# Layer 0 a whole tile ahead, set products on GpSimd, and another order of the first loads in an eight-core interaction kernel

**Profile.** How to read it: one execution, slowest core, us unless ns; L and a number is a source line. 1 busy time by engine, 2 the same in 40 slices (tenths; PEclk the granted TensorE clock), 3 DMA queues, 4 the chain that set the end, 5 groups by cost and what they waited for, 6 DMA issues and landing times.

```text
span 318.6 us, 2826 instructions; the slowest of 8 cores (313.0 to 318.6 us)
## 1 busy us (share of the span) xinstructions
PE 267.9 (84%) x888; PEld 165.4 (52%) x888; DVE 225.4 (71%) x131; ACT 188.5 (59%) x203; POOL 239.2 (75%) x82
## 2 busy tenths in 40 slices
PE   0008699899759989999999997999999999999985
PEld 0003254546345656565656564565656566565574
DVE  0005792979099795969686899979696969696971
ACT  1001763677085675849494948586767767676632
POOL 5773089499358999999979759798888888886510
PEclk9999699999959999999999999999999999999999
DMA  3898799899905999939593921899948678000000
GB/s 97 177 225 178 154 235 223 173 222 242 207 2 125 204 243 231 216 82 214 137 206 97 214 52 26 198 223 219 212 98 174 147 177 208 1 0 0 0 2 0
DMA packets 22640, 46.52 MB, mean 146 GB/s; under 512 B 13377, under 2 KB 13906, under 8 KB 18658
## 3 DMA queue, kind: packets, MB, share of 16 engines
q1 hardware_dynamic: 20050, 42.81, 60.9%
q10 hardware_dynamic: 1552, 2.50, 3.2%
q0 software_dynamic: 1024, 1.05, 2.0%
HBM read 43.06 MB, written 2.10 MB: 142 GB/s over the span
## 4 chain that ended last, share of the span: by engine, by line
PE 42%; POOL 18%; issue 18%; ACT 10%; DVE 5%; DMA 4%; SPq 2%; ACTq 0%; DVEq 0%; POOLq 0%
POOL zl L258 16%; PE y L666 12%; PE y L642 12%; PE y L659 10%; ACT zh L417 7%; PE y L672 6%; ACT left L400 3%; POOL rows L249 2%; DVE z L563 2%; DMA xhigh<-x_rows 2%; DMA z<-in_w 1%; DVE zp L556 1%; SPq L285 1%; DVE zl L569 1%; PE y L651 1%
## 5 line engine op out<-in xcount | busy, mean ns | idle before, releaser
L258 POOL TENSOR_TENSOR zl<-z,zh 128x2048 fp32r<-128x2048 f32 x45 | 207.8, 4623 | 55.0 <-ACT zh L417 54.6
L563 DVE TENSOR_TENSOR z<-left,xrot 128x2048 f32<-128x2048 f32 x48 | 109.2, 2278 | 0.0
L417 ACT ACTIVATE zh<-z 128x2048 fp32r<-128x2048 f32 x48 | 91.7, 1911 | 19.1 <-DVE z L563 18.8
L666 PE MATMUL y<-zh,w1h 128*128 128x512 f32 x192 | 78.5, 409 | 13.8 <-ACT zh L417 13.8
L400 ACT ACTIVATE left<-y,cols 32x512 f32<-32x512 f32 (+1 forms) x96 | 62.3, 649 | 41.1 <-PE y L651 24.6
L642 PE MATMUL y<-z,w 128*128 128x512 f32 x128 | 60.4, 617 | 25.1 <-issue 25.1
L666 PE MATMUL y<-zh,w1l 128*128 128x512 f32 x192 | 76.2, 397 | 0.0
L659 PE MATMUL y<-zp,w1p 128*128 128x512 f32 x128 | 60.6, 618 | 6.5 <-DVE zp L556 6.5
L556 DVE TENSOR_TENSOR zp<-left,xrot 128x2048 f32<-128x2048 f32 (+1 forms) x17 | 36.7, 2163 | 40.1 <-issue 38.7
L672 PE MATMUL y<-zl,w1h 128*128 128x512 f32 x192 | 57.3, 422 | 0.2 <-POOL zl L258 0.2
L666 PEld LDWEIGHTS y<-zh,w1h 128*128 128x128 f32 x192 | 36.8, 191 | 28.7 <-ACT zh L417 20.9
(11 more groups left out here) (38 smaller groups left out, 61.9 us busy)
## 6 DMA issues: line engine op xcount, KB each, us to landing
xrot<-x_rows SPq DMA_DIRECT2D x124, 256.0 KB
xoth<-x_rows SPq DMA_DIRECT2D x60, 64.0 KB
x_rows<-rows SPq DMA_DIRECT2D x30, 64.0 KB, 8.4
xrot<-x_rows SPq DMA_DIRECT2D x8, 128.0 KB
z<-in_w ACTq DMA_DIRECT2D x1, 768.0 KB
zps<-zqh SPq DMA_DIRECT2D x12, 64.0 KB, 8.2
z<-in_w ACTq DMA_DIRECT2D x1, 640.0 KB
xlow<-x_rows SPq DMA_DIRECT2D x9, 64.0 KB, 7.3
```

The source lines that it names most:

```text
L258: nc.gpsimd.tensor_tensor(zl[:, i, :, :], z[:, i, :, :], zh[:, i, :, :].bitcast(F32), ALU.subtract).then_inc(z_low[i], 1)
L417: nc.scalar.activation(zh[:, i, :, :], z[:, i, :, :], ACT.Copy).then_inc(z_high[i], 1)
L563: nc.vector.tensor_tensor(z[:, i, :, :], hidden, x, ALU.mult).then_inc(z_made[i], 1)
L666: mm = nc.tensor.matmul(y1[:, t % 2, :], w[:, i, j, :], zh[:, i, j, :], start=False, stop=False)
```

**Old kernel.**

| what | us |
|---|---|
| median of 3 runs (320.58 to 321.98) | 321.96 |
| profiled execution | 320.46 |
| its span, slowest core | 318.6 |
| PE busy | 267.9 (84%) |
| GpSimd busy | 239.2 (75%) |
| VectorE busy | 225.4 (71%) |
| ScalarE busy | 188.5 (59%) |

**Task.**

```python
# 32 embeddings per sample, then a compressed interaction network
e = jnp.stack([tbl_0[ids[:, 0]], ..., tbl_31[ids[:, 31]]], axis=1)        # (1024, 32, 64)
hidden = e; finals = []
for i, (w, b) in enumerate(zip([w0, w1], [b0, b1])):                      # w0 (128, 32*32), w1 (128, 64*32)
    z = jnp.einsum('bhd,bfd->bhfd', hidden, e).reshape(B, hidden.shape[1] * 32, 64)
    y = jax.nn.relu(jnp.einsum('bcd,oc->bod', z, w) + b[None, :, None])
    if i == 0: hidden, direct = y[:, :64], y[:, 64:]
    else:      direct = y
    finals.append(direct)
z = jnp.concatenate(finals, axis=1).sum(-1)                               # (1024, 192)
h = jnp.concatenate([z, dense_ctx], axis=1)
h = jnp.maximum(h @ W_top1 + b_top1, 0); h = jnp.maximum(h @ W_top2 + b_top2, 0)
return h @ W_top3
```

**Change tried.** In TensorE's order layer 0 of tile t + 1 stands at the head of tile t (in tile 0, behind the first split unit); hidden rows are read out behind the third rounding, into one buffer instead of two. The products and low parts of the two sets, and `za` of tiles 2 and 3, go from VectorE to GpSimd, and the third subtraction of tile 14 too; the set is loaded ahead of the tile's x rows. x rows of tile 0 are loaded from two queues, most weights are issued behind tile 0's write and come in parts, 12 gathers instead of 10 stand ahead of the loop. TensorE multiplies zeros, 8 times ahead of the first layer 0 and 3 times behind it. Cut to its core:

```diff
+ALONE_EARLY = 2
-EARLY_GATHERS = 10
+EARLY_GATHERS = 12
+WARM_BEFORE, WARM_BETWEEN = 8, 3
...
-        za = sb("za", [P, N])
+        za = sb("za", [P, 2, N])
...
-        left = ps("left", [P, 2, LEFTS, N])
-        topA = left[:, :, :, :].rearrange("p s l n -> p (s l) n")
+        topA = ps("topA", [P, 2 * LEFTS, N])
+        left = topA[:, 0:LEFTS, :]
...
# GpSimd
+            pool.wait_ge(alone_made, ALONE_EARLY)
             for t in range(TILES):
+                if t in SET_AT:
+                    products_set(SET_AT.index(t))
                 low1(0, t)
                 if t + EARLY_GATHERS < TILES:
                     gather(t + EARLY_GATHERS, 0)
+                if t in SET_AT:
+                    low_set(SET_AT.index(t))
                 if t < LAST:
                     low1(1, t)
                 if t + EARLY_GATHERS < TILES:
                     gather(t + EARLY_GATHERS, 1)
-                if t < LAST - 1:
+                if t == 0:
+                    products_alone_late()
+                if t < LAST:
                     low1(2, t)
...
# SyncE's queue
             sp.wait_ge(x_written[0], 32)
-            load_start(0)
-            load_start(1)
-            load_x(0, [1])
+            load_other(sp, 0, LOWER)
+            load_start(sp, 0, LOWER)
+            load_start(sp, 1, LOWER)
+            load_alone(sp, 0)
+            load_x(sp, 0, [1], LOWER)
...
+                if t + 1 in SET_AT:
...
+                    load_set(k)
                 n = t // PAIR_TILES + 1
...
                     load_other(sp, u)
-                    sp.wait_ge(z_made[NSPLIT - 1], t + 1)
-                    load_x(u, range(2))
-                if t + 1 in SET_AT:
...
-                    load_set(k)
+                    sp.wait_ge(plain_made, 2 * (t + 1))
+                    sp.wait_ge(z_made[1], t + 1)
+                    load_x(sp, u, [0])
+                    sp.wait_ge(z_made[0], t + 1)
+                    sp.wait_ge(z_made[2], t + 1)
+                    load_x(sp, u, [1])
...
# ScalarE
             act.wait_ge(gathered[0], 16 * GATHERS)
+            write_x(act, 0, 1)
+            act.dma_start(w0_st, w0_stacks).then_inc(w0_stack_in, 16)
             act.dma_start(w1p[:], w1_blocks[:, 0, :, :]).then_inc(w1p_in, 16)
+            act.dma_start(w1s[:, 0, :, :], w1_blocks[:, 1, :, :]).then_inc(w1_in[0], 16)
             act.dma_start(cols[:], columns).then_inc(cols_in, 16)
-            act.dma_start(w1s, w1_blocks[:, 1:, :, :]).then_inc(w1_in, 16)
             act.wait_ge(x_written[0], 32)
-            load_other(act, 0)
-            load_alone(act, 0)
+            load_other(act, 0, UPPER)
+            load_start(act, 0, UPPER)
+            load_start(act, 1, UPPER)
+            load_x(act, 0, [1], UPPER)
+            act.dma_start(w1s[:, 1:, :, :], w1_blocks[:, 2:, :, :]).then_inc(w1_in[1], 16)
+            round_weights(slice(0, 1))
...
             place_other(0)
...
             for t in range(TILES):
                 round1(0, t)
-                if t:
-                    last_out(t - 1)
+                if t == 0:
+                    place_other(1)
+                elif t + 2 < TILES:
+                    place_other(t + 2)
                 if t in SET_AT:
                     round_set(SET_AT.index(t))
                 round1(1, t)
-                if t == 0:
-                    place_other(1)
-                elif t + 1 < TILES:
-                    hidden_out(t + 1, 0)
                 round1(2, t)
                 if t + 1 < TILES:
-                    if t == 0:
-                        hidden_out(t + 1, 0)
+                    hidden_out(t + 1, 0)
+                    direct_out(t + 1)
                     hidden_out(t + 1, 1)
-                    direct_out(t + 1)
-                if t + 2 < TILES:
-                    place_other(t + 2)
+                if t == 0:
+                    place_other(2)
+                if t:
+                    last_out(t - 1)
...
# VectorE
+            for t in range(1, TILES):
+                if t + 1 < TILES:
+                    products0(t + 1)
+                sum_direct(t)
+                products1(0, t)
+                if t > 1:
+                    sum_last(t - 2)
+                products_plain(t, 1)
                 products1(1, t)
+                products1(2, t)
...
# TensorE
+            pe.wait_ge(zeros_made, 1)
+            pe.wait_ge(x_written[0], 32)
+            keep_warm(WARM_BEFORE)
             pe.wait_ge(w0_folded, 2)
             layer0(0)
-            keep_warm(WARM_BETWEEN, w0)
+            keep_warm(WARM_BETWEEN)
             pe.wait_ge(w1p_in, 16)
...
             for t in range(TILES):
...
+                if t and t + 1 < TILES:
+                    layer0(t + 1)
                 layer1_plain(t)
                 if t:
                     layer1_low(2, t - 1)
...
                 layer1_high(0, t)
                 if t == 0:
-                    layer1_high(1, t)
-                    layer1_high(2, t)
...
-                if t + 1 < TILES:
-                    layer0(t + 1)
+                    layer0(1)
+                layer1_low(0, t)
...
+                layer1_high(1, t)
+                layer1_high(2, t)
...
                 layer1_low(1, t)
             layer1_low(2, LAST)
```

More of the change, by code:

```diff
@@ L58 @@
 KINDS = FIRST_KINDS + PAIR_TILES
-WARM_BEFORE, WARM_BETWEEN = 0, 0
 def build(nc, ids, table, w0_pairs, w0_stacks, w1_blocks, W_top1, W_top2, columns, dense, out):
@@ L141, in build @@
         cols_in = sem("cols_in")
-        w1_in = sem("w1_in")
+        w1_in = [sem(f"w1_in{i}") for i in range(2)]
         w1p_in = sem("w1p_in")
@@ L147, in build @@
         stack_folded = sem("stack_folded")
+        zeros_made = sem("zeros_made")
         wp_high = sem("wp_high")
@@ L158, in build @@
         alone_made = sem("alone_made")
+        alone_late_made = sem("alone_late_made")
         set_in = sem("set_in")
@@ L189, in build @@
         LEFT_PARTS = (2, 4)
+        LOWER, UPPER = range(GROUPS // 2), range(GROUPS // 2, GROUPS)
         LAST = TILES - 1
@@ L216, in second_loads, with load_x, load_start @@
             return (t // X_SLOTS + 1) * X_LOADS
+        def load_x(eng, t, halves, groups=range(GROUPS)):
+            s = t % X_SLOTS
+            for h in halves:
+                for g in groups:
+                    src = x_rows(t, RIGHTS * g + UNIT * h, [[N, FIELDS], [1, UNIT * N]])
+                    eng.dma_start(
+                        xrot[FIELDS * g:FIELDS * (g + 1), s, UNIT * h:UNIT * (h + 1), :].rearrange("p j n -> p (j n)"),
+                        src).then_inc((x_second_in if h else x_first_in)[s], 16)
+        def load_start(eng, h, groups):
+            n = UNIT // 2
+            for g in groups:
+                src = x_rows(0, RIGHTS * g + n * h, [[N, FIELDS], [1, n * N]])
+                eng.dma_start(xrot[FIELDS * g:FIELDS * (g + 1), 0, n * h:n * (h + 1), :].rearrange("p j n -> p (j n)"),
+                              src).then_inc(x_start_in[h], 16)
         def load_alone(eng, t):
@@ L228, in write_x, with load_other @@
             eng.dma_start(dst, rows[:, t, :, :]).then_inc(x_written[t], 16)
-        def load_other(eng, t):
-            for g in range(GROUPS):
+        def load_other(eng, t, groups=range(GROUPS)):
+            for g in groups:
                 eng.dma_start(xoth[FIELDS * g:FIELDS * (g + 1), t % OTHER_SLOTS, :],
@@ L259, in low1, with products_alone_late, products_set, low_set @@
                                         ALU.subtract).then_inc(z_low[i], 1)
+            def products_alone_late():
+                for t in range(ALONE):
+                    pool.wait_ge(alone_in[t], 32)
+                nc.gpsimd.tensor_tensor(za[:, 1, :], xlow[:], xhigh[:], ALU.mult).then_inc(alone_late_made, 1)
+            def products_set(k):
+                pool.wait_ge(set_in, 32 * set_pairs_before(k + 1))
+                if k:
+                    pool.wait_ge(set_high, k)
+                    pool.wait_ge(set_low, k)
+                mine = slice(0, PAIR_ROWS * len(SETS[k]))
+                nc.gpsimd.tensor_tensor(zq[mine, :], xlow[mine, :], xhigh[mine, :], ALU.mult).then_inc(set_made, 1)
+            def low_set(k):
+                pool.wait_ge(set_high, k + 1)
+                if k:
+                    for s in range(STACK_SLOTS):
+                        used = [n for n in range(SETS[0][0], SETS[k][0]) if n % STACK_SLOTS == s]
+                        pool.wait_ge(stack_in[s], len(used) * STACK_LOADS)
+                mine = slice(0, PAIR_ROWS * len(SETS[k]))
+                nc.gpsimd.tensor_tensor(zql[mine, :], zq[mine, :], zqh[mine, :].bitcast(F32),
+                                        ALU.subtract).then_inc(set_low, 1)
             for t in range(EARLY_GATHERS):
@@ L277, in _ @@
             sp.dma_start(id_base[:], ids).then_inc(ids_in, 16)
[L279 to L295, removed]
             def load_set(k):
@@ L319, in _ @@
             write_x(sp, 0, 0)
-            write_x(sp, 0, 1)
```

(161 more changed lines are left out.)

**Forecast.** Four bounds: TensorE nearly the limit in the middle, VectorE's wait for the set in tile 2, the start, and GpSimd against the gains. 322 - 8 - 10 - 8 - 2 + 3 = 297 us; taken as 296 us, range 288 to 304 us.

**Effect.** Run time went down by 5.0%.

The changed kernel takes 305.67 us (304.6 to 305.7) against 321.4 us (now over four executions): 0.950 of the time before, with an interval of 0.946 to 0.954. It is 16 us faster; 26 us were forecast, and the time lies 1.7 us above the forecast's range of 288 to 304 us. Executions in which the cores of one die ran at a lower granted clock are left out of the ranges and ratios here. The profiled execution took 304.63 us; its slowest core is core 3, with a span of 302.7 us (before also core 3, 318.6 us).

A forecast was written before the change was run, and what follows sets the result against it.

The forecast's parts named there:

- About 0.6 us from each of some 13 tiles, 8 us: Middle tiles: layer 0 a tile ahead takes the next tile's hidden rows off the path to the third rounding, saving 8 us.
- The sets on GpSimd and loaded earlier, 10 us: Tiles 2 and 8: VectorE no longer stops for the set's load, 8.5 us in tile 2, saving 10 us.
- The start, 8 us: Start: warm matmuls give about 6 us, earlier x rows perhaps 3 us; 8 us after the cost of the zeros.
- GpSimd holds tiles 0 to 3, 3 us back: Tiles 0 to 3: GpSimd's subtractions and gathers, 15.8 us a tile, exceed TensorE's 15.6 us; 3 us given back.
- The tail, 2 us: Tail: GpSimd takes one subtraction that VectorE did, gaining 2 us.
- One left buffer ties VectorE and ScalarE into a loop of over 17 us: Every tile: strongest way to a slower end, over 17 us instead of 15, near 325 us; slower by over 0.5%: 0.03.

**Why the prediction missed its range.**

**Main cause.** The gain is layer 0 a whole tile ahead, together with the orders of ScalarE and VectorE that need it. With layer 0 alone put back behind the first split unit the kernel took 376.3 us against 305.7 us, with 20.3 us a tile against 15.3 us. With the sets put back on VectorE it stayed at 305.5 us, without the zeros at 305.5 us, and with the first loads in their old order at about 307 us; none of these carries the gain. The 376.3 us are more than the 321.4 us of the kernel before, so they show that the new orders need layer 0 ahead, and not how large its own share is. How it works is in the traces: TensorE's 13.8 us of waits for ScalarE's rounding fell to 0.1 us, and between 100 and 280 us it was busy 180.0 of 180 us, where before it was busy 171.7 us. The separate shares of the two engines' orders, of the single left buffer, of the x rows loaded in two halves in the loop, of the two more early gathers and of the smaller moves to GpSimd were not measured.

- *About 0.6 us from each of some 13 tiles, 8 us.* Right, and a little small: 16.2 us became 15.3 us a tile, 0.9 us from each of the eleven tiles from tile 4 on (the tile with the second set gained more). I had taken TensorE's own work as 15.6 us a tile; it is 15.3 us.
- *The sets on GpSimd and loaded earlier, 10 us.* The size came, the reason was wrong. Tiles 1 to 4 took 11.2 us less, but with the sets back on VectorE and loaded late the stretch from the plain products of tile 2 to those of tile 3 still took 15.4 us; before the change it took 24.8 us. VectorE's wait for the set in tile 2, 8.5 us before the change, was 2.4 us there, and TensorE, which had layer 0 and the earlier products in hand, did not wait. I had priced VectorE's wait by itself and not asked how much of it the new order already covers.
- *The start, 8 us.* This is the step that failed. The prediction took 6 us from warm matmuls and 3 us from earlier x rows, less what the zeros cost. Instead the plain products of tile 0 began at 40.5 us and not at 35.5 us on the slowest core, 5 us later, where 8 us less were forecast: 13 us of error. In the kernel's time the warm passes were worth nothing: without zeros it took the same 305.5 us. On three cores they did shorten the first layer 0, on core 3 from 6.5 to 3.9 us, but hidden rows there began only at 37.7 us. On the other five the zeros ended at 17.8 to 21.4 us, TensorE then stood 4 to 11 us before layer 0, and its eight passes took 5.4 to 6.6 us again. The longest of these waits, in PE's timeline on core 2:

```profile
29.35 5.82 PE L677 MATMUL y<-z,w 128*128 128x512 f32 x8 [11.06 <-issue]
```

- *What holds the start.* Two things. On cores 1 and 3, one of which was the slowest in three of four executions, hidden rows came at 37.6 to 37.7 us, 8 to 11 us after the records of layer 0 end, because the count of its last matmul came that late; why is open, but without zeros core 3 had them at 29.6 us. On other cores the x rows are late: VectorE's first product began at 19.9 to 28.0 us, against 20.8 to 23.7 us before, and later than before on five of eight cores. Without zeros one core had its x rows only at 31.6 us, and the slowest of eight cores sets the time. The first 40 us are full of transfers: the DMA engines were busy all the time from 12 to 40 us on core 3, at 255 GB/s.
- *Missed: tile 0.* The prediction had no term for it. The new order puts the copy of tile 2's other rows behind the hidden rows of tile 1, and VectorE's next product waits 7.5 us for it. With that one copy moved ahead of the third rounding, tile 0 (from its plain products to those of tile 1) took 24.0 us instead of 29.5 us and the kernel 302.9 us instead of 305.7 us. The other half was lost again in tile 2, to GpSimd and the x rows.
- *GpSimd holds tiles 0 to 3, 3 us back.* Not in the changed kernel, whose start is so late that GpSimd keeps up: 15.4 us from tile 2 to 3. It showed once tile 0 was shorter: 17.1 us on core 3, with TensorE waiting 1.4 us for a subtraction.
- *The tail, 2 us.* The size is right: 22.6 us became 20.8 us. That the moved subtraction made it was not tested.
- *One left buffer ties VectorE and ScalarE into a loop of over 17 us.* It did not come; TensorE's 15.3 us stayed the longest.

So the loop and the tail gave 25 us where 17 us were forecast, net of GpSimd, and the start and tile 0 took 9 us where 8 us were to be won.

**What to carry to other kernels.**

When one change moves work off an engine and also gives its consumer a tile of lead, price the wait under the new order: the lead may already cover it, and the move is then worth nothing. A start that must pass through full DMA queues on eight cores is set by the slowest core and by the next wait behind; here, shortening one engine's part of it moved the wait and not the end. An instruction order that pays in the loop has to be followed through its first tile, where the slots that it relies on are still empty.

**What the hardware showed that I had not expected.**

- The count of a matmul can come long after its record ends. Cores 1 and 3 began the first hidden rows at 37.5 to 37.7 us in the trace of the changed kernel and in those with the old loads, the early copy and the sets on VectorE, although the records of layer 0 had ended 6.5 to 11 us before; without zeros they began at 31.2 and 29.6 us. In the five traces with zeros, 13 of 40 cores began the hidden rows 3.5 to 11 us after the records; in the three without, all 24 began 0.1 us after them. The zeros are not the whole condition: in the kernel with layer 0 late, traced on another chip, cores 1 and 3 did not wait, and cores 4, 5 and 7 did (36.8, 37.7 and 37.6 us). All late cores of a trace lay on one die. The profile models the end of a matmul's record, so the count is the surer of the two; what held it is open.
- VectorE's product of two operands in SBUF waits for the GpSimd instruction beside it. In the kernel before, the set's low part (96 x 512) took 4.97 us beside a subtraction; in the kernel with the sets back on VectorE it took 0.67 us where no subtraction had begun, and the set's product 2.00 us where one had. The timelines of the kernel before and of that kernel:

```profile
191.12 4.60 POOL L258 TENSOR_TENSOR zl<-z,zh 128x2048 fp32r<-128x2048 f32 x1 [3.09 <-ACT zh L417]
191.30 4.97 DVE L532 TENSOR_TENSOR zql<-zq,zqh 96x512 fp32r<-96x512 f32 x1
```

```profile
173.70 4.57 POOL L280 TENSOR_TENSOR zl<-z,zh 128x2048 fp32r<-128x2048 f32 x1 [0.28 <-ACT zh L443]
...
174.62 2.28 DVE L599 TENSOR_TENSOR z<-topA,xrot 128x2048 f32<-128x2048 f32 x1
176.81 2.00 DVE L558 TENSOR_TENSOR zq<-xlow,xhigh 96x512 f32<-96x512 f32 x1
...
180.94 0.67 DVE L568 TENSOR_TENSOR zql<-zq,zqh 96x512 fp32r<-96x512 f32 x1
181.36 4.73 POOL L280 TENSOR_TENSOR zl<-z,zh 128x2048 fp32r<-128x2048 f32 x1 [3.09 <-ACT zh L443]
```

The product ended at 178.81 us, 0.54 us after the subtraction that had begun first; the low part before ended 0.55 us after its subtraction. The Trainium skill, page "SBUF — State Buffer", section "Who interferes with whom", says that a VectorE instruction with two SBUF inputs contends with a GpSimd instruction that reads SBUF, that the shared ports are an exclusive lock, and that the order of issue decides who blocks; these rows agree. The product of a hidden row that began at 174.62 us, whose left operand lies in PSUM, kept its 2.28 us beside the same subtraction.
